# TensorE's order within a slot of the first attention: the work in bank 7 ahead of the gram product

## What was changed

Only TensorE's program order changes. Within a slot, the gram product comes after the squares of the semantic norm, after the wait for bank 7 and after most of the work in bank 7. It still stands ahead of `natural_scores`, `turn_max0`, `project_first`, `scores0` at u = 0, 12 and 18, and ahead of all the work in bank 7 that only the last element has (`turn_rows`, `queries`, `keys`, `value_part`). The programs of ScalarE, VectorE and GpSimd are the same.

```diff
                 if u in (4, 8):
                     scores0(b, u // 4 + 1)
-                gram_rows(b, u)
 
                 if u in ((4, 8, 12, 16) if b == B - 1 else (5, 9, 13, 17)):
                     sem_squares(b, u // 4 - 1)
@@
                 if after and u == 14:
                     ip_values(c, bank[7])
+
+                gram_rows(b, u)
                 if after and u in (11, 14, 15, 16):
                     natural_scores(c, (11, 14, 15, 16).index(u))
```

## The program it belongs to

```python
probs_t = softmax(q @ k_t.T * attn_scale)          # 512 x 73 for each head
text_out = probs_t @ v_t
qsem = l2norm(probs_t @ text_ehs)                  # only its product with ip_n is needed
sem = qsem @ l2norm(ip_ehs).T
probs_ip = softmax(q @ k_ip.T * attn_scale + 0.5 * sem) * spatial_mask
out = (text_out + probs_ip @ v_ip) @ W_out + b_out + x
```

## Baseline

| what | value |
|---|---|
| profiled execution | 1206.08 us, span 1204.3 us |
| TensorE busy (PE) | 1115.3 us, 93% of the span |
| VectorE (DVE), ScalarE (ACT), GpSimd (POOL) busy | 67%, 41%, 41% |
| gram products (line 1576) | 44.4 to 253.5 us of the span |
| 105 to 155 us: busy of 50 us | PE 45.20, DVE 33.78, ACT 28.33 |
| granted TensorE clock, 105 to 155 us | 0.97 |

### Its profile

One profiled execution on the slowest core, in us unless ns is written; L12 is line 12 of the kernel. 1 busy time (PEld: TensorE's weight loads), 2 busy tenths in 40 slices (PEclk: granted clock), 3 DMA queues, 4 the chain that ended last, 5 costly groups with the idle time before them and its releaser, 6 DMA issues.

```text
span 1204.3 us, 18355 instructions
## 1 busy us (share of the span) xinstructions
PE 1115.3 (93%) x7156; PEld 692.6 (58%) x7156; DVE 806.5 (67%) x1561; ACT 496.3 (41%) x724; POOL 496.5 (41%) x288
## 2 busy tenths in 40 slices
PE   7689988889999999999999999998988999999898
PEld 5344444355555655556555565554555676776777
DVE  5465768676777667666676667766238787778584
ACT  2446554534445334443344433343234434343211
POOL 5425371409644454444444656445303423122000
PEclk9699998899999999999999999998998999999999
DMA  6010102000000000000000000011000000000001
GB/s 142 1 45 1 45 1 56 1 1 1 1 2 1 1 1 1 1 23 1 1 1 1 22 1 1 1 40 49 25 1 12 23 1 1 1 1 1 1 12 33
DMA packets 17716, 16.63 MB, mean 14 GB/s; under 512 B 4428, under 2 KB 15072, under 8 KB 17632
## 3 DMA queue, kind: packets, MB, share of 16 engines
q1 hardware_dynamic: 15200, 13.84, 4.1%
q10 hardware_dynamic: 2431, 1.63, 0.5%
HBM read 14.15 MB, written 1.31 MB: 13 GB/s over the span
## 4 chain that ended last, share of the span: by engine, by line
PE 78%; DVE 13%; issue 4%; ACT 3%; DMA 0%; POOL 0%; SPq 0%; DVEq 0%; ACTq 0%
PE scores L1941 10%; PE scores L1900 9%; PE scores L1534 6%; PE scores L1576 4%; PE scores L1882 4%; PE scores L2114 4%; PE scores L1904 3%; PE scores L1535 3%; PE scores L1536 3%; PE scores L1975 3%; PE scores L1537 3%; PE scores L2216 3%; PE scores L2228 3%; PE scores L2242 2%; PE scores L1954 2%
## 5 line engine op out<-in xcount | busy, mean ns | idle before, releaser
L1290 DVE TENSOR_REDUCE nmax<-scores 128x2 fp32r<-128x1024 f32 x160 | 195.6, 1222 | 63.6 <-PE scores L1882 63.4
L854 ACT ACTIVATE prob<-scores 128x1024 f32<-128x1024 f32 x108 | 105.6, 1026 | 157.3 <-PE scores L1904 157.3
L641 POOL TENSOR_TENSOR ksum<-prob 128x1024 f32<-128x1024 f32 x27 | 64.8, 2401 | 220.9 <-PE scores L1954 179.6
L693 ACT ACTIVATE attnT<-scores 13x512 f32<-13x512 f32 (+2 forms) x142 | 83.7, 589 | 170.4 <-PE scores L1941 79.6
L665 POOL TENSOR_TENSOR prob<-prob,inv 128x616 f32<-128x616 f32 x40 | 50.8, 1269 | 191.6 <-DVE inv L1451 191.6
L1941 PE MATMUL scores<-prob,vals 128*64 128x512 f32 x432 | 104.6, 605 | 0.0
L854 ACT ACTIVATE probT<-scores 128x1024 f32<-128x1024 f32 x52 | 50.9, 1026 | 79.2 <-PE scores L1904 79.2
L1900 PE MATMUL scores<-q_hi,k_hi 64*128 64x512 f32 x320 | 65.5, 403 | 10.7 <-issue 8.5
L1882 PE MATMUL scores<-k_hi,q_hi 64*128 64x512 f32 x320 | 71.9, 445 | 2.4 <-DVE nmax L1290 1.4
L1904 PE MATMUL scores<-mrow,ones_r 64*128 64x512 f32 x320 | 66.3, 408 | 7.8 <-DVE mrow L1296 7.6
L645 POOL TENSOR_TENSOR ksum<-ksum,prob 128x1024 f32<-128x1024 f32 x27 | 64.4, 2384 | 5.0 <-ACT prob L854 3.0
(11 more groups left out here) (333 smaller groups left out, 2609.9 us busy)
## 6 DMA issues: line engine op xcount, KB each, us to landing
resid<-x ACTq DMA_DIRECT2D x4, 320.0 KB, 6.9
w2v<-L_xattn_a_wv SPq DMA_DIRECT2D x1, 1280.0 KB, 6.9
w2k<-L_xattn_a_wk SPq DMA_DIRECT2D x1, 1280.0 KB, 5.5
out<-attnT SPq DMA_DIRECT2D x4, 320.0 KB, 2.5
wo<-L_xattn_a_wo SPq DMA_DIRECT2D x1, 800.0 KB, 5.1
w2o<-L_xattn_a_wo SPq DMA_DIRECT2D x1, 800.0 KB, 8.5
w_room<-L_xattn_a_wq SPq DMA_DIRECT2D x2, 320.0 KB, 3.1
w_room<-L_xattn_a_wq SPq DMA_DIRECT2D x8, 80.0 KB, 3.0
```

Source lines behind the costliest of these rows:

```text
L641: nc.gpsimd.tensor_tensor(total, a[:, 0:2 * BANK], a[:, 2 * BANK:4 * BANK], ALU.add)\
L693: nc.scalar.activation(out, in_, ACT.Copy, scale=scale).then_inc(done.up(), 1)
L854: nc.scalar.activation(ring[(2 * g + c // 2) % 3][:, half:half + 2 * BANK], two, ACT.Exp)\
L1290: nc.vector.tensor_reduce(nmax[:, g % 2, i, 0:D1 + 1:D1], scores[:, 0:2, :], X, ALU.max, negate=True)\
```

## Measured

Change in run time: +7.2%.

The changed kernel takes 1295.53 us (median of 4 runs, 1294.54 to 1300.72) beside 1207.19 us for the kernel before: a ratio of 1.0724, 95% interval 1.0683 to 1.0765, or about 88 us more.

A forecast was written before the change was run, and what follows sets the result against it. TensorE, busy most of the time, was taken to be paced by the round trip through bank 7. Delays of 22, 22 and about 10 us summed to 54, less 6 for overlap, giving 1256 us, range 1230 to 1280.

The forecast's parts named there:

- the sum: The forecast's added delays around bank 7: 22, 22 and about 10 us, together 54, less 6 for overlap.
- A query 1.45 us later, fifteen times, 22 us: Query slots: ScalarE's copy starts when the gram copy ends, not at 111.08; 1.45 us later, fifteen queries, about 22 us.
- Slots that VectorE empties, 27 at an estimated 0.8 us: Some 27 other slots with work in bank 7: next work delayed, estimated at 0.8 us each, 22 us.
- The bound of 1.7 us: Where VectorE alone empties bank 7: gram product (1.02 us) and VectorE's product (0.68) come in between, at most 1.7 us.
- 6 us were taken off for overlap: Deduction of 6 us for overlap from the forecast's summed delays of 54 us.
- The slots that keep gram first, 10 us: Slots 17 to 19 and the last element's own work: gram product now waits for bank 7, a further 10 us or so.
- The way to the other side: Bank 7 work freed from stalled gram products: all 9.3 us of idleness before them vanishes, 1199 us; chance of faster 0.02.

## Afterwards

### Why the prediction was wrong in its size

The forecast was slower, 1256 us (1230 to 1280); it came to 1295.53 us, with a cost of 88 us instead of the 48 of the sum. The direction was right, and so was the main cause. The size was not: the sum had no term for the clock, and it priced the query slots and the slots that VectorE empties too low.

**The main cause of the measured time** is that the change turned the order round on TensorE alone. ScalarE and VectorE still handle the gram product first in their queues. So the emptying of bank 7, the PSUM bank through which the slot's other work goes, waits for a product that is now issued behind that work, and TensorE waits for the emptying with nothing left to do. With ScalarE and VectorE turned round too, and TensorE's new order kept, the kernel took 1229.39 us: 5.7 of 7.2 points came back, and the fifteen slots with queries, 37.5 us longer in all after the change, were back to within 0.2 us. With the gram product also returned ahead of the wait in the slots where it keeps its place before the work in bank 7, it took 1215.17 us, 0.5% over the kernel before. ScalarE's queue is the main one: turned round alone, with the exponentials moved behind its copies too, it gave back 44 us. VectorE's alone gave back 6 us, which is within the intervals.

In a query slot of the changed kernel, ScalarE's copy of the query starts only at 156.58 us, behind its copy of the gram rows (155.04) and an exponential (155.66), though TensorE had started the query at 152.95, ahead of the gram product. The Trainium skill, PSUM — Partial Sum Buffer, section "Engine vs sequencer instructions", says that the queues of ScalarE and VectorE are strict FIFO and that matmuls start and complete in program order. The trace agrees.

**No term for the clock: this step failed most.** The sum took its durations from rows at the full clock and priced the new waits as waits alone. In the first attention TensorE's granted clock fell from a mean of 0.95 to 0.84, and the same matmuls kept it busy for 217.2 us instead of 187.6: 30 us that the forecast did not hold. That the lower clock costs time and does not merely fill waits was shown with 28 useless products placed in the waits: the clock rose to 0.95 and the kernel took 1279.98 us, about 16 us less than without them. How much of the 30 us lay on the path beyond these 16 stays open. The Trainium skill, TensorE: Matmul & The Clock Gate, section "Why this matters for your kernels", warns of idle gaps between bursts of matmuls as the cause of drops in throughput in the middle of a kernel. The trace agrees in kind: the drop comes with the new waits and goes when they are filled.

**A query 1.45 us later, fifteen times, 22 us: right for the order, too low for the slot.** The fifteen slots took 37.5 us more. At the full clock and with no other work between the copies, a slot was measured at 4.14 us against 2.66 before the change: 1.48 us (in a kernel that does each gram product twice, which keeps the clock up). Two things were missing from the term. In slots 5 and 9 ScalarE computes half of an exponential between the gram rows and the query; before the change that fell into slack, now it delays the query's copy by 0.92 us (155.66 to 156.58). Order and exponential together make the 2.37 to 2.39 us that these six slots took more. The other nine took 1.80 to 3.12 us more, with gram products such as one of 1.91 us instead of 1.02. With the clock back up through the 28 useless products, seven of the nine were at 1.38 to 1.48 us.

**Slots that VectorE empties, 27 at an estimated 0.8 us: too low, and miscounted.** Beside the queries, the kernel has 36 slots with work in bank 7 ahead of the gram product, 21 of them emptied by VectorE alone. The bound of 1.7 us held for the transpose in slot 13, which delayed the next work by 1.46 us. It did not hold everywhere: over the fifteen slots of the first three elements that VectorE alone empties, the next work came 1.15 us later on average, and in five of them 1.71 to 2.50 us later. Halving the bound for squares and scores that "fill part of the wait" rested on no row, and 6 us were taken off for overlap on top. In all, TensorE's idle time grew by 59 us, where the forecast after that deduction held 48.

**The slots that keep gram first, 10 us:** about 13 us measured (1229.39 us with the wait ahead of them, 1215.17 us without, both with ScalarE and VectorE turned round).

**The way to the other side** did not occur, and its 9.3 us were misread: they were idleness ahead of the weight loads of the gram products, while the matmuls themselves had only 2.0 us ahead of them. There was little to gain. After the change the matmuls had 22.8 us of idleness ahead of them, most of it waits for the emptying of bank 7.

### What to carry to other kernels

Where several engines hand buffers round, the order of work on one of them is half a decision: each consumer's queue must serve the pieces in the order in which the producer now makes them, or the first piece waits for the second. When a change opens waits on TensorE, price them twice, as idle time and as the lower clock of the matmuls between them, and look at what else sits in the consumer's queue between the two pieces. Work that is off the path in one order may be the only thing that fills the wait in it.

### What was not expected of the hardware

Waits that come back in slot after slot (2.99 and 2.08 us ahead of a query and of the work after it; none over 3.0 us in the first attention) went with a mean clock of 0.77 to 0.88 over stretches of 50 to 60 us of the first attention; before the change it was 0.93 to 0.97 there. Matmuls without use, in those waits, made the kernel faster: 56 matmul instructions more (7212 against 7156), for the same total busy time (1145.6 us against 1145.5), and about 16 us less in all.
